# Projecting V ahead of the weighing of V in the cross-attention loop of a Perceiver block

**Profile.** One profiled execution on the slowest core, in us unless ns is written; L12 is line 12 of the kernel. 1 busy time (PEld: TensorE's weight loads), 2 busy tenths in 40 slices (PEclk: granted clock), 3 DMA queues, 4 the chain that ended last, 5 costly groups with the idle time before them and its releaser, 6 DMA issues. The chain is left out here.

```text
span 2607.7 us, 102881 instructions
## 1 busy us (share of the span) xinstructions
PE 2407.5 (92%) x44640; PEld 1985.3 (76%) x44640; DVE 1836.6 (70%) x3908; ACT 1226.1 (47%) x2728; POOL 838.5 (32%) x732
## 2 busy tenths in 40 slices
PE   7999999999988858999996999998987999999997
PEld 6888888888855546888874777777776888888885
DVE  5777777777766673222226889888986788888886
ACT  4666666666544433332325666666663232332332
POOL 3333333332221112333435344443222233233231
PEclk9999999999998958999998999999998999999998
DMA  6455555554313162111107767778763000000000
GB/s 197 146 152 158 153 155 156 157 157 121 93 53 125 52 239 104 52 48 48 50 30 231 233 192 223 216 224 230 200 195 107 2 3 2 11 11 11 11 11 26
DMA packets 171903, 298.94 MB, mean 115 GB/s; under 512 B 26296, under 2 KB 104252, under 8 KB 161984
## 3 DMA queue, kind: packets, MB, share of 16 engines
q1 hardware_dynamic: 164640, 275.57, 34.9%
q0 software_dynamic: 6816, 16.79, 2.0%
HBM read 170.75 MB, written 78.77 MB: 96 GB/s over the span
## 5 line engine op out<-in xcount | busy, mean ns | idle before, releaser
L801 ACT ACTIVATE prob_x<-ps_score_x,neg_max_x 128x257 f32<-128x257 f32 x1024 | 402.5, 479 | 259.2 <-DVE neg_max_x L853 258.7
L853 DVE TENSOR_REDUCE neg_max_x<-ps_score_x 128x2 f32<-128x514 f32 x512 | 328.8, 683 | 91.7 <-PE ps_score_x L687 91.4
L698 PEld LDWEIGHTS ps_v_x<-v_wide_x,probT_x 128*32 128x32 f32 x18432 | 289.8, 109 | 134.3 <-issue 128.2
L698 PE MATMUL ps_v_x<-v_wide_x,probT_x 128*32 128x68 f32 x18432 | 337.2, 224 | 30.9 <-issue 25.8
L877 DVE STREAM_TRANSPOSE probT_x<-prob_x 128x1152 f32<-128x1152 f32 x256 | 343.9, 1344 | 0.0
L1015 POOL TENSOR_TENSOR ctxT_x_lo<-ready,ctxT_x_hi 128x514 fp32r<-128x514 f32 x128 | 153.2, 1197 | 388.8 <-ACT ctxT_x_hi L780 388.8
L2371 POOL TENSOR_TENSOR rot_s<-turned_s,swapped_s 128x512 f32<-128x512 f32 x128 | 164.4, 1296 | 326.6 <-DVE swapped_s L2300 287.3
L1015 POOL TENSOR_TENSOR split<-loaded,split 128x514 fp32r<-128x514 f32 x128 | 153.0, 1195 | 324.5 <-ACT split L780 324.5
L230 PE MATMUL ps_x<-split,w_q_x_hi 128*128 128x258 f32 x1024 | 209.2, 302 | 22.1 <-POOL split L1015 17.7
L687 PE MATMUL ps_score_x<-kT_x,q_x 32*64 32x257 f32 x4096 | 178.3, 402 | 23.6 <-ACT prob_x L801 18.6
L1911 DVE TENSOR_TENSOR hid_moe<-ps_up_moe,silu_moe 128x512 f32<-128x512 f32 x71 | 49.1, 692 | 203.3 <-PE ps_up_moe L230 203.3
(11 more groups left out here) (290 smaller groups left out, 5997.7 us busy)
## 6 DMA issues: line engine op xcount, KB each, us to landing
v_wide_x<-v_x SPq DMA_DIRECT2D x512, 76.5 KB, 2.3
v_out_x<-v_x SPq DMA_DIRECT2D x128, 306.0 KB, 3.5
v_wide_x<-v_out_x SPq DMA_DIRECT2D x512, 76.5 KB, 2.7
ready<-ctx SPq DMA_DIRECT2D x32, 1028.0 KB, 6.0
loaded<-ctx SPq DMA_DIRECT2D x32, 1028.0 KB, 6.6
gate_whole<-moe_experts SPq DMA_DIRECT2D x32, 256.0 KB, 3.2
lo_out<-gate_whole SPq DMA_DIRECT2D x32, 256.0 KB
w_moe<-lo_out SPq DMA_DIRECT2D x8, 1024.0 KB, 8.8
```

The lines of the kernel that those rows point to most:

```text
L698: ins = pe.do.matmul(self.ps_v[r * T:(r + 1) * T, b % 2, :, :], self.probT[b % 3][:, r, n * T:(n + 1) * T], self.v_wide[b % 4][:, :, r, n, ...
L801: act.do.activation(self.prob[b % 3][:, r, 0:S], self.ps[:, r, 0:S], ACT.Exp, bias=self.neg_max[b % 2][:, r:r + 1]).then_inc(*s.exp.at(tag ...
L853: dve.do.tensor_reduce(self.neg_max[b % 2][:, r], self.ps[:, r, 0:S], AX_X, ALU.max, negate=True).then_inc(*s.neg_max.at(tag, b, half))
```

**Starting point.**

- median of 3 runs: 2610.69 us (2609.5 to 2617.5)
- profiled execution: its own time: 2609.5 us
- profiled execution: span: 2607.7 us
- TensorE (PE) busy: 2407.5 us (92%)
- VectorE (DVE) busy: 1836.6 us (70%)
- ScalarE (ACT) busy: 1226.1 us (47%)
- GpSimd (POOL) busy: 838.5 us (32%)
- mean granted TensorE clock: 0.964

**Task.**

```python
def _L0_xattn_ref(q, k, v, Wq, bq, Wk, bk, Wv, bv, Wo, bo):      # q: layernorm(x); k = v = ctx_1024
    H, D = 16, 16
    qh = (q @ Wq.T + bq).reshape(B, Nq, H, D).transpose(0, 2, 1, 3)     # Nq = 32
    kh = (k @ Wk.T + bk).reshape(B, Nkv, H, D).transpose(0, 2, 1, 3)    # Nkv = 257
    vh = (v @ Wv.T + bv).reshape(B, Nkv, H, D).transpose(0, 2, 1, 3)
    attn = softmax(einsum('bhqd,bhkd->bhqk', qh, kh) * D ** -0.5)
    out = einsum('bhqk,bhkd->bhqd', attn, vh)
    return out.transpose(0, 2, 1, 3).reshape(B, Nq, C) @ Wo.T + bo
```

**Patch.** In the first cross-attention, TensorE's projection of V for batch i+2 moves ahead of the weighing of V for batch i-2 within the step, and VectorE's `keep_weighed` moves behind `turn_v`. In the second cross-attention (`v_is_k`) the order stays what it was on both engines.

```diff
@@ def tensor(self, pe) @@
             if i < B:
                 scores(i)
+            if i + 2 < B and not self.v_is_k:
+                for half in range(2):
+                    project_v(i + 2, half)
             if 0 <= i - self.lag < B:
                 weigh_v(i - self.lag)
             if i + 2 < B:
-                if not self.v_is_k:
-                    for half in range(2):
-                        project_v(i + 2, half)
                 for m in range(KD):
                     project_k(i + 2, m)
@@ def vector(self, dve) @@
                 find_max(i, 1)
-            p, odd = divmod(i - self.lag - 1, 2)
-            if not odd and 0 <= p < B // 2 and not self.v_is_k:
-                keep_weighed(p)
             if i + lead < B:
                 turn_v(i + lead)
-            if not odd and 0 <= p < B // 2 and self.v_is_k:
+            p, odd = divmod(i - self.lag - 1, 2)
+            if not odd and 0 <= p < B // 2:
                 keep_weighed(p)
             if 1 <= i <= B:
                 turn_prob(i - 1)
```

**Predicted.** The prediction took TensorE to bound the kernel in the first cross-attention. Its terms summed as 2610.7 + 25 (tile switches) - 3 (saved waits) = 2633 us; it predicted 2632 us, in a range of 2611 to 2643 us.

**Effect.** The edit cost 0.93% of the run time.

| | before | after |
|---|---|---|
| median of 5 runs each | 2610.69 us (2603.4 to 2617.5) | 2636.59 us (2625.34 to 2637.73) |
| ratio | | 1.0093 (95% interval 1.0074 to 1.0112) |
| span of the profiled execution | 2607.7 us | 2630.1 us |
| TensorE busy, over all stages | 2407.5 us | 2430.4 us |

The account below looks back on a forecast made before the run.

Parts of the forecast that it names:

- TensorE bounds the loop, and the change adds one switch of 0.20 us to each of 124 steps, 25 us in all.: First cross-attention: TensorE busy 149.67 of 150 us; a second switch per step from 128x128 to small tiles adds 25 us.
- The drain of 0.39 us behind the scores stays, whichever of the two follows.: TensorE, first cross-attention: the 0.39 us drain behind the scores stays, with V behind it in place of the weighing.
- the strongest case on the other side, 2587 us: V's loads may overlap the draining scores, saving up to 0.39 us per step, 49 us; faster by over 0.3%: chance 0.13.
- A later weighing saves about 3 us of waits.: TensorE, first cross-attention: the waits a later weighing could save are small; 3 us taken off.
- VectorE has slack, and the step doesn't wait for it, so its part is neutral.: First cross-attention: putting V's two transposes ahead of the normalisation costs nothing, as VectorE is busy 111 of 150 us.
- the sum of 2633 us: Whole kernel: 2610.7 us before, plus 25 us for switches, less 3 us for saved waits.

**Why the prediction was right, and which step of it was not.**

The forecast was 2632 us, in 2611 to 2643 us; 2636.59 us were measured, against 2610.69 us before (ratio 1.0093, 1.0074 to 1.0112). The main cause of the loss is that TensorE goes once more per step from a projection of 128x128 tiles to small tiles. At such a boundary 0.32 us pass between two loads where 0.12 us pass between two loads of projections. 101 of the 127 intervals from one batch's scores to the next are longer by 0.20 us (4.90 to 5.10 us in a step without queries, output projection or a tile to turn), and the loop of the first cross-attention grows from 690.2 to 711.3 us.

- *TensorE bounds the loop, and the change adds one switch of 0.20 us to each of 124 steps, 25 us in all.* Right. When the kernel after was given one more switch each way per step, by cutting the weighing in two, it took 2669.87 us and its loop grew by another 36.8 us, close to 124 times the 0.20 + 0.10 us that the trace of the kernel before shows for a switch there and back. When the weighing was put last in the step, so that a step had one switch to small tiles again, the plain steps went back to 4.91 us, though the weighing stood later still; the whole kernel took 2623.76 us. That the number format changes at the same boundary, from F32R to F32, is not the cause: in the kernel before, a load in F32 at 128x128 follows a projection after 0.14 us, and scores in F32 follow that load only after 0.30 us. The Trainium skill states the rule, on the page "TensorEngine Tiling (Array Packing)", under "Tiling Modes", "Key Properties": changing the tiling mode, and not merely the tile, drains TensorE. The traces agree, and give the size that the sum needs: about 0.20 us from a projection to small tiles, about 0.10 us from the weighing to a projection or to the scores, and 0.39 us behind the scores.
- *The drain of 0.39 us behind the scores stays, whichever of the two follows.* Right: V's loads did not slip in beneath the scores, and the idle time only changed its owner (37.1 us before V's loads in the kernel after, 40.4 us before those of the weighing in the kernel before, both from 100 to 650 us). With that the strongest case on the other side, 2587 us, fell away.
- *A later weighing saves about 3 us of waits.* The size came out near, in part by luck. 24.8 us of switches less the 21.1 us by which the loop grew leaves 3.7 us. But 1.6 us of that is one interval (6.61 us before, 5.22 us after, with a switch more), in which the kernel before had a single stop of 1.47 us inside a weighing; no run shows that a later weighing removes it. Another 1.1 us comes from the pairs of steps in which the queries are prepared: they lasted 5.87 and 5.36 us up to 6.39 and 5.35 us before, and 5.74 and 5.97 us after, with little spread. The remaining 1 us is scattered.
- *VectorE has slack, and the step doesn't wait for it, so its part is neutral.* This step was wrong, though the sum did not suffer. Even before the change TensorE's loads stood still now and then for a turned V, as for 0.50 us at 427.49 us. With VectorE's new order alone (V turned ahead of the normalisation) the kernel took 2621.27 us, and its loop 8.9 us more than before: the normalisation no longer filled a wait for V, the exponentials were turned 0.45 us later in some 30 steps, and the weighing started 0.3 us late in them. With TensorE's new order alone (V projected ahead of the weighing) it took 2660.32 us, and its loop 47.1 us more: VectorE stood 1.50 us behind the late weighing before it turned V, and TensorE waited for V's PSUM bank, 0.4 us in every second step. Together they cost 21.1 us, less than the 56.0 us of the two alone. With both, the exponentials are turned about 0.3 us after the scores' first load in such a step, and the weighing starts only 2.26 us after it, so nothing waits for them; and V, turned first, frees the bank in time. A share of busy time (111 of 150 us for VectorE) gave no sign of this, since these waits come from the order and not from the load.

The medians differ by 25.9 us and the two profiled executions by 22.4 us. 21.1 us is traced to the loop; ahead of it the kernel after was 3.3 us faster, behind it 4.6 us slower. The remainder is no more than runs of one kernel differ by (2603.4 to 2617.5 us before). So the sum of 2633 us met the time of the whole kernel more closely (3.6 us) than its terms could promise.

**What to carry to other kernels.**

Where TensorE bounds a loop, count the changes of tile shape in one turn of the loop, and read the price of each from the starts of the weight loads on its two sides: here an order that keeps the small-tile matmuls in one run beat those that spread them among full-size ones, with the same instructions. Two engines that share a ring of buffers have to be reordered together; before moving one instruction on the engine with slack, find the wait that it fills now, and the wait that it would stand in later. A busy share of 99.9% doesn't show such drains, so compare the time from the first to the last instruction of one tile, or the number of matmuls done in equal stretches.

**What the runs showed of the hardware that was not expected.**

- The price of a switch was the same whatever the small tiles were: from a projection to the 32x64 tiles of the scores 0.32 us between loads, and to the 128x32 tiles of the weighing 0.32 to 0.33 us, against 0.12 us between two projections. Going from the weighing's small tiles to the scores' took as long (1.21 us from its first load) as going to a projection (1.20 us).
- The tile shape sets the price, and the number format doesn't: from a projection in F32R to a turn in F32, both at 128x128, the loads start 0.14 us apart, and from that turn to the scores, both in F32, 0.30 us.
- A short run of small tiles costs as much as a long one: 40 loads of the weighing between the two halves of V's projection lengthened a plain step by 0.33 us, out and back.
- A run of equal small-tile loads can stand still once without any engine named for it: 1.47 us in one weighing of the kernel before, and six times, for 6.5 us together, in the kernel with the weighing last. Two traces can differ by some us in this alone.
